# Local attention: norms repeated by copies, sums of squares before the transposes, weighing in 32-column tiles

## The edit

The repeating matmuls of the norms and the split of `rn` into two parts go; SyncE issues 16 copies in each sequence, each of one row of `rn` to 32 rows of a new buffer `rep`, and VectorE multiplies by that. The sums of squares come ahead of the transposes of z, which now wait for the clipped sums, since both use `bank_m`. A weighing takes four heads, in tiles of 32 columns: the sums of weights into `bank_7`, then the two halves of the heads into `bank_o`; the columns of w_v and the rows of w_o are ordered on the host to fit. The inversion of the sums of weights and the product with it are done twice a sequence, not four times.

```diff
+            def period(p, par):
+                s = p + 1
+                if live(s):
+                    sp.wait_ge(s_["rnorm"], count(s, 1))
+                    if live(s - 1):
+                        sp.wait_ge(s_["normed"], count(s - 1, 4, 3))
+                    for u in range(4):
+                        for j in range(4):
+                            sp.dma_start(g["rep"][u][32 * j:32 * j + 32, :], g["rn"][32 * u + j:32 * u + j + 1, :].unsqueeze(1).broadcast_to([1, 32, T])
+                                         ).then_inc(s_["rep_in"][u // 2], 16)
+
+            periods(sp, period)
...
             def transpose_z(s):
                 pe.wait_ge(s_["z_in"], count(s, 1))
 
-                if live(s - 3):
-                    pe.wait_ge(s_["mT"], count(s - 3, 1))
-                elif live(s - 2):
-                    pe.wait_ge(s_["ssq"], count(s - 2, 1))
-                elif live(s - 1):
-                    pe.wait_ge(s_["hT_psum"], count(s - 1, 2, 1))
+                if live(s - 1):
+                    pe.wait_ge(s_["ssq"], count(s - 1, 1))
...
             def project_v(s, i, par):
-                if i == 0:
-                    pe.wait_ge(s_["normed"], count(s, 4, 3))
-                if i == 1:
-                    pe.wait_ge(s_["v"], count(s, 2, 0))
+                if i == 0 and live(s - 2):
+                    pe.wait_ge(s_["logd"], count(s - 2, 2, 1))
+                elif i == 1 or live(s - 1):
+                    pe.wait_ge(s_["v"], count(s, 2, i - 1))
...
-                if live(s + 1):
-                    pe.wait_ge(s_["hT_psum"], count(s + 1, 2, 1))
+                if live(s - 2):
+                    pe.wait_ge(s_["mT"], count(s - 2, 1))
                 else:
-                    pe.wait_ge(s_["mT"], count(s - 2, 1))
+                    pe.wait_ge(s_["hT_psum"], count(s, 2, 1))
...
-            def repeat_norms(s, pair):
-                pe.wait_ge(s_["rn_lo"], count(s, 1))
-
-                if pair == 1:
-                    pe.wait_ge(s_["normed"], count(s, 4, 1))
-                elif live(s - 1):
-                    pe.wait_ge(s_["v"], count(s - 1, 2, 1))
-                for i in range(2):
-                    dst, rep = bank_7[:, i * T:(i + 1) * T], g["head_rep_r"][:, (2 * pair + i) * 128:(2 * pair + i + 1) * 128]
-                    nc.tensor.matmul(dst, rep, g["rn_hi"][:], start=True, stop=False)
-                    last = nc.tensor.matmul(dst, rep, g["rn_lo"][:], start=False, stop=True)
-                last.then_inc(s_["rep_mm"], 1)
...
-            def weigh(s, c, par):
-
-                pe.wait_ge(s_["p"], count(s, 2, c // 2))
-                if c == 0:
-                    pe.wait_ge(s_["v"], count(s, 2, 1))
-                if c > 0 or live(s - 1):
-                    pe.wait_ge(s_["oT"], count(s, 4, c - 1))
-                for den in range(2):
+            def weigh(s, group, par):
+
+                pe.wait_ge(s_["p"], count(s, 2, group))
+                pe.wait_ge(s_["v"], count(s + 1 if live(s + 1) else s, 2, 1))
+                if group > 0 or live(s - 1):
+                    pe.wait_ge(s_["oT"], count(s, 2, group - 1))
+
+                def head_tiles(dst, lhs, first):
                     for kt in range(2):
-                        for a in range(2):
-                            h = 2 * c + a
-                            src = g["probs"][:, h, 192:320] if kt else g["probs"][:, h, 0:192]
-                            lhs = g["ones"][:] if den else g["v"][par][:, kt, h * DB:(h + 1) * DB]
-                            dst = bank_o[64 * a:64 * a + 64, den * T + (128 if kt else 0):den * T + (256 if kt else 192)]
-                            last = nc.tensor.matmul(dst, lhs, src, start=(kt == 0 and den == 0), stop=(kt == 1),
-                                                    skip_group_check=True)
-                last.then_inc(s_["o_mm"], 1)
+                        for j in range(4):
+                            src = g["probs"][:, 4 * group + j, 192:320] if kt else g["probs"][:, 4 * group + j, 0:192]
+                            last = nc.tensor.matmul(dst[32 * j:32 * j + 32, (128 if kt else 0):(256 if kt else 192)], lhs(kt, j), src,
+                                                    start=(kt == 0 and first), stop=(kt == 1), skip_group_check=True)
+                    return last
+
+                def v_of(half):
+                    def lhs(kt, j):
+                        at = ((2 * group + half) * 4 + j) * 32
+                        return g["v"][par][:, kt, at:at + 32]
+                    return lhs
+
+                head_tiles(bank_7[:, 0:T], lambda kt, j: g["ones"][:], True).then_inc(s_["den_mm"], 1)
+                head_tiles(bank_o[:, 0:T], v_of(0), True)
+                head_tiles(bank_o[:, T:2 * T], v_of(1), False).then_inc(s_["o_mm"], 1)
...
-                if live(p):
-                    repeat_norms(p, 1)
                 if live(p - 2):
-                    weigh(p - 2, 2, par)
+                    weigh(p - 2, 1, par)
                 if live(p + 1):
                     project_qk(p + 1, 2, 1 - par)
                 if live(p - 1):
                     score_t(p - 1, 0, 1 - par)
-                if live(p - 2):
-                    weigh(p - 2, 3, par)
                 if live(p):
                     project_v(p, 0, par)
                 if live(p + 1):
                     project_qk(p + 1, 3, 1 - par)
                 if live(p):
                     project_v(p, 1, par)
+                if live(p + 1):
+                    sum_squares(p + 1)
                 if live(p + 2):
                     transpose_z(p + 2)
                 if live(p):
                     score(p, 1, par)
-                if live(p + 1):
-                    sum_squares(p + 1)
                 if live(p - 1):
                     weigh(p - 1, 0, 1 - par)
                 if live(p + 2):
                     project_qk(p + 2, 0, par)
                 if live(p - 1):
                     score_t(p - 1, 1, 1 - par)
-                    weigh(p - 1, 1, 1 - par)
-                if live(p + 1):
-                    repeat_norms(p + 1, 0)
                 if live(p - 2):
                     project_out(p - 2, 0, par)
...
             def apply_norms(s, pair, par):
 
-                dve.wait_ge(s_["rep_mm"], count(s, 2, pair))
+                dve.wait_ge(s_["rep_in"][pair], 128 * count(s, 1))
                 dve.wait_ge(s_["summed"], 2 * count(s, 4, 2 * pair + 1))
                 if live(s - 2):
                     dve.wait_ge(s_["p_mm"], count(s - 2, 2, pair))
                 for side in range(2):
                     u = 2 * pair + side
                     nc.vector.tensor_tensor(g["heads"][par][u][:], g["unit"][u][:],
-                                            bank_7[:, side * T:(side + 1) * T].unsqueeze(1).broadcast_to([128, 2, T]),
+                                            g["rep"][u][:].unsqueeze(1).broadcast_to([128, 2, T]),
                                             ALU.mult).then_inc(s_["normed"], 1)
 
-            def set_oT(s, c, par):
-                dve.wait_ge(s_["invd"], count(s, 4, c))
-                if c == 0 and live(s - 2):
+            def set_oT(s, group, par):
+                dve.wait_ge(s_["invd"], count(s, 2, group))
+                dve.wait_ge(s_["o_mm"], count(s, 2, group))
+                if group == 0 and live(s - 2):
                     dve.wait_ge(s_["out_mm"], count(s - 2, 2, 1))
-                nc.vector.tensor_tensor(g["oT"][par][:, c, :], bank_o[:, 0:T], g["inv_den"][:], ALU.mult).then_inc(s_["oT"], 1)
+                nc.vector.tensor_tensor(g["oT"][par][:, 2 * group:2 * group + 2, :], bank_o[:].rearrange("p (h t) -> p h t", h=2),
+                                        g["inv_den"][:].unsqueeze(1).broadcast_to([128, 2, T]), ALU.mult).then_inc(s_["oT"], 1)
...
-                    set_oT(p - 2, 2, par)
+                    set_oT(p - 2, 1, par)
                 if live(p):
                     apply_norms(p, 1, par)
                 if live(p + 1):
                     rotate(p + 1, 2)
-                if live(p - 2):
-                    set_oT(p - 2, 3, par)
                 if live(p - 3):
                     half_stats(p - 3)
                 if live(p + 1):
                     rotate(p + 1, 3)
+                if live(p + 1):
+                    clip_squares(p + 1)
                 if live(p):
                     row_max(p, 1, par)
-                if live(p + 1):
-                    clip_squares(p + 1)
                 if live(p):
                     cut_max(p, par)
                 if live(p - 1):
                     set_oT(p - 1, 0, 1 - par)
                 if live(p + 2):
                     rotate(p + 2, 0)
-                if live(p - 1):
-                    set_oT(p - 1, 1, 1 - par)
...
-                    act.wait_ge(s_["rn_lo"], count(s - 1, 1))
+                    for pair in range(2):
+                        act.wait_ge(s_["rep_in"][pair], 128 * count(s - 1, 1))
```

(68 more changed lines are left out.)

## What the kernel has to compute

```python
h = shift_token(x)
q, k, v = jnp.split(h @ wqkv, 3, axis=-1)      # 8 heads of 64
q = l2norm(q) * qs
k = l2norm(k) * ksc
q, k = rotary_xpos(q, k)
o = local_attention(q, k, v)                   # windows of 64 and the window before
x = x + o @ wo
...
def l2norm(t):
    return t / jnp.clip(jnp.linalg.norm(t, axis=-1, keepdims=True), 1e-12)
```

## The kernel as it stood

| What | Value |
|---|---|
| Time, median of 3 | 2611.49 us (2610.95 to 2611.55) |
| Profiled execution: its own time, span | 2613.31 us, 2611.7 us |
| Share of the span: TensorE, VectorE, ScalarE, GpSimd | 91%, 63%, 53%, 37% |
| Busy in 1000 to 1100 us (local attention, layer 1): TensorE, VectorE, ScalarE, GpSimd | 100.00, 66.75, 48.64, 33.31 us |
| Granted TensorE clock there, share of full speed | 1.00 |
| Busy in 900 to 1100 us: weighing (L925, its four kinds), norms repeated (L851, L852) | 65.5 us, 20.3 us |
| One square (L1169), one half of a rotation (L1057, L1058) | 594 ns, 690 ns, 681 ns |
| One clip of the sums of squares (L1064) | 415 ns |

### Its profile

How to read it: one execution, slowest core, us unless ns; L and a number is a source line. 1 busy time by engine, 2 the same in 40 slices (tenths; PEclk the granted TensorE clock), 3 DMA queues, 4 the chain that set the end, 5 groups by cost and what they waited for, 6 DMA issues and landing times. The chain is left out here.

```text
span 2611.7 us, 82084 instructions
## 1 busy us (share of the span) xinstructions
PE 2368.1 (91%) x29440; PEld 1841.1 (70%) x29440; DVE 1640.1 (63%) x3922; ACT 1387.4 (53%) x2865; POOL 966.5 (37%) x1608
## 2 busy tenths in 40 slices
PE   5999999999857999999999949769999999999599
PEld 3666666666635777777877739757787777777499
DVE  3666766666635666666666627556666666666276
ACT  2666666666633555445544438635554455554276
POOL 2445444544423333333333205433333333333055
PEclk7999999999987999999999979879999999999899
DMA  3000000000010000000000001100000000000001
GB/s 101 2 1 0 0 0 0 0 0 0 1 33 1 2 1 0 0 0 0 0 0 0 1 14 31 51 1 2 1 0 0 0 0 0 0 0 1 15 27 38
DMA packets 31913, 21.15 MB, mean 8 GB/s; under 512 B 3484, under 2 KB 29896, under 8 KB 31688
## 3 DMA queue, kind: packets, MB, share of 16 engines
q1 hardware_dynamic: 31816, 19.86, 2.5%
HBM read 10.94 MB, written 8.39 MB: 7 GB/s over the span
## 5 line engine op out<-in xcount | busy, mean ns | idle before, releaser
L757 POOL TENSOR_TENSOR b_unit<-b_rot_c,b_rot_s 128x256 f32<-128x256 f32 x512 | 364.0, 732 | 742.7 <-DVE b_rot_s L1058 538.2
L555 DVE TENSOR_REDUCE a_row_max<-quad 128x2 f32<-128x256 f32 (+1 forms) x512 | 261.2, 552 | 141.2 <-PE quad L446 141.1
L276 POOL TENSOR_SCALAR_AFFINE_SELECT a_probs<-a_probs 128x256 f32<-128x256 f32 x512 | 199.8, 408 | 322.1 <-ACT a_probs L649 322.0
L1157 ACT ACTIVATE b_log_den<-bank 128x256 f32<-128x256 f32 x256 | 98.7, 385 | 392.0 <-PE bank L925 390.8
L1057 DVE TENSOR_TENSOR b_rot_c<-bank,b_tab_c 128x512 f32<-128x512 f32 x256 | 176.6, 690 | 195.6 <-ACT b_sq_all L1169 195.6
L1082 DVE TENSOR_TENSOR b_oT<-bank,b_inv_den 128x256 f32<-128x256 f32 x256 | 108.8, 425 | 261.5 <-ACT b_inv_den L1161 261.5
L649 ACT ACTIVATE a_probs<-quad 128x768 f32<-128x768 f32 x256 | 206.6, 807 | 104.3 <-PE quad L422 100.2
L1169 ACT ACTIVATE b_sq_all<-bank 128x512 f32<-128x512 f32 x256 | 152.0, 594 | 198.6 <-PE bank L815 190.4
L1021 DVE TENSOR_REDUCE b_row_max<-quad 128x4 f32<-128x512 f32 (+1 forms) x256 | 198.9, 819 | 85.9 <-PE quad L877 85.9
L1150 ACT ACTIVATE b_probs<-quad 128x1280 f32<-128x1280 f32 x128 | 158.5, 1238 | 129.3 <-PE quad L907 129.2
L925 PE MATMUL bank<-b_probs,b_v 128*64 128x192 f32 (+1 forms) x2048 | 195.6, 312 | 5.7 <-DVE b_oT L1082 5.7
(11 more groups left out here) (181 smaller groups left out, 6429.5 us busy)
## 6 DMA issues: line engine op xcount, KB each, us to landing
out<-c_res SPq DMA_DIRECT2D x64, 128.0 KB, 1.8
xa<-L_attn_x_dram SPq DMA_DIRECT2D x32, 128.0 KB, 2.1
a_sel_raw<-a_sel_dram SPq DMA_DIRECT2D x1, 1024.0 KB, 6.4
b_sq_all<-b_w_qk_dram SPq DMA_DIRECT2D x2, 512.0 KB, 3.9
c_w<-c_w_dram SPq DMA_DIRECT2D x2, 342.0 KB, 2.9
b_rope<-b_rope_dram SPq DMA_DIRECT2D x1, 512.0 KB, 3.5
b_sq_all<-b_w_v_dram SPq DMA_DIRECT2D x2, 256.0 KB, 4.1
b_w_o<-b_w_o_dram SPq DMA_DIRECT2D x2, 256.0 KB, 3.4
```

The costliest lines, as they stand in the source:

```text
L276: nc.gpsimd.affine_select(out=diag, in_=diag, pattern=[[0, 2], [1, 128]], compare_op=ALU.is_ge, fill=0.0, base=0, channel_multiplier=-1).t ...
L555: nc.vector.tensor_reduce(row_maxs[par][:, i, h:h + 2], pair_s[:, :, cols], AX.X, ALU.max).then_inc(max_set, 1)
L757: nc.gpsimd.tensor_tensor(g["unit"][u][:, half, :], g["rot_c"][u % 2][:, half, :], g["rot_s"][u % 2][:, 1 - half, :], ALU.add).then_inc(s_ ...
```

## Measured

The kernel now needs 16.4% more time.

The changed kernel takes 3040.47 us (median of 4, 3037.01 to 3042.81) against 2611.52 us before in the same comparison: a ratio of 1.1638, 95% interval 1.162 to 1.1656. It is slower by 429 us. From the first to the last inversion of the norms in layer 1 the sequences of before come 22.24 us apart (799.9 to 1489.4 us, 31 steps), those of after 28.94 us (803.2 to 1700.3 us): 6.70 us more, and 64 times that is 429 us. The whole loss is in this stage, the same amount in each sequence.

What follows compares the result with a forecast made beforehand. TensorE, busy without a gap in the local attention, was taken to bound the kernel: 1.2 (norms) + 1.0 (weighing) - 0.6 (hole) = 1.6 us a sequence, times 64 about 102 us, giving 2510 us. Range 2435 to 2595, 8 in 10.

Steps and rivals of the forecast that it cites:

- the one on the copies: SyncE's 16 copies a sequence: at least 0.42 us an issue, about 7 us; first eight some 6 us after the norms.
- just hidden: VectorE's multiplication by the copied norms follows a rotation that ends late, so the copies' time was expected not to show.
- The price of an issue: Each copy issued by SyncE takes at least 0.42 us, so 16 take about 7 us.
- Other tiles and other order: Local attention: weighing in 32-column tiles gains about 1.0 us a sequence; sums before the transposes cost a 0.6 us hole.
- Fewer matmuls: TensorE no longer repeats the norms: 0.58 us a pair, a gain of about 1.2 us a sequence.
- The hole ahead of the transposes: Transposes of z wait for the clipped sums: about 2.5 us against some 1.9 us of other work, near 0.6 us lost.
- the scores' 41 ns: Rate of the scores' passes with 32 rows; by it the weighing's 96 new passes cost 3.9 us, taken as 4.0.
- the 62 ns of the sums of squares: Rate of 256-column passes into 32 columns; 3.75 us for the weighing by columns, 6.0 us by passes in the slower case.
- the 78 ns a pass of the old tiles: Old weighing on TensorE: 16 passes in 1.24 us, 4.96 us a sequence, called no better than one after the other.
- The way to the other side: Weighing 1.0 us longer, late copies adding 1.5 us to the 0.6 us hole: net loss 1.9 us a sequence; slower 0.18.

## Afterwards

### Why the prediction was wrong

The prediction was faster, 2510 us in a range of 2435 to 2595. The kernel takes 3040.47 us, 429 us more than before. The step that failed is the one on the copies: the first eight were to be there some 6 us after the norms, at 0.42 us for an issue and about 2 us for a landing, and "just hidden" behind other work. In the run they were there 11.3 us after the norms, and TensorE waited for them.

**The main cause.** The norms arrive late, because every copy reads one row of SBUF 32 times and all eight rows that one product needs give out their bytes through one way at about 27 GB/s. The norms were ready at 1151.75 us and the first eight copies at 1163.03, 11.3 us later; TensorE stood idle for 5.7 us of it and then ran its scores at 1.2 GHz, 3.9 us for what had taken 1.95 us. Idle time and lower clock together are 7.7 us in that sequence. With all copies made but not waited for (the product took the norms of the sequence before) the kernel took 2534.86 us: the lateness costs 506 us, and what is left of the change gains 80 us on the 2614.59 us of before in that comparison. With the same number of copies of the same size, but each from 32 different rows, it took 2590.38 us; with 512 bytes in each packet instead of 1 KB, 2622.28 us in one run; with neighbouring copies from rows 64 apart, 2656.12 us; from rows 32 apart, 3039.1 us, no gain. So neither the issue nor the number of packets was the cause, but the way out of SBUF that the source rows share. The Trainium skill, SBUF - State Buffer, Door 1: The DMA port swizzle, states this sharing: rows 0 to 3 and 32 to 35 lie on one port, rows 64 apart on different ones, and a port moves about 27.2 GB/s; the runs agree, with 32 KB in 1.2 us.

**The price of an issue** was also low. 0.42 us was the length of one issue at the start of the kernel; these copies follow one another at 0.63 us when nothing holds them up. Eight of them and a landing of 1.9 us are 6.3 us after the first issue, near the 6 us forecast. With copies of that pace, each from 32 different rows, TensorE still waited 0.85 us a sequence for the product: they aren't quite hidden even so.

**Other tiles and other order: right. Fewer matmuls: overrated.** With the copies alone undone, and the norms repeated by matmuls again, the kernel took 2570.06 us, 1.7% faster than before. The weighing fell from 4.96 to 3.54 us a sequence, a gain of 1.4 us where 1.0 was forecast: 96 passes at 37 ns, near the scores' 41 ns; the 62 ns of the sums of squares were for passes of 256 columns, not 160. The hole ahead of the transposes, forecast at 0.6 us, is 0.64 us. The prediction called the 78 ns a pass of the old tiles of 64 columns no better than one after the other. That reading was wrong, though the sum didn't use it: passes of f32 operands over the whole array come to 135 ns for 160 columns (the row stands in the last section). Of the gain of 1.2 us from the removed matmuls less than half was seen: the kernel without them and without a wait for the copies is 35 us faster than the one with them (2534.86 against 2570.06 us), 0.55 us a sequence. Of the missing 0.65 us, 0.2 lie in TensorE's wait for ScalarE to empty the bank of V's projection, which is 0.2 us a sequence with these matmuls and 0.4 without; the rest stays open.

**The way to the other side** that the prediction gave, to 2735 us, named late copies, but gave them 1.5 us a sequence and put the rest on slow tiles. The tiles were fast; the lateness was 7.9 us a sequence (506 us over 64 sequences), and 2735 us was far too little for it.

### What to carry to other kernels

A copy that repeats one row over many partitions isn't priced by its bytes at the usual rate, nor by its issue: look at which source rows are in flight together, since what shares a way out of SBUF comes one after the other (here 27 GB/s, 1.2 us for 32 KB). Before a result is sent round by copies, lay the time from the source being ready to its use, in the order of the queues, against all copies in a row, at a pace from copies of the same kind; the trace of before had none, and then the range has to say so. When a busy engine loses work, its other waits grow (here the one for V's bank, from 0.2 to 0.4 us a sequence), and a long idle time of TensorE can cost more than itself (here 5.7 us, with 3.9 us at the lower clock behind them).

### What the runs showed of the hardware

- Source rows: 32 reads of one row, 1 KB each, take about 1.2 us (27 GB/s); neighbouring copies from rows 32 apart don't overlap (issue 1.07 us in the median, landing 5.4 us), those from rows 64 apart do (0.59 us, 2.7 us), and spread over 32 rows a copy lands in 1.9 us.
- Copies that kept the DMA engines busy for 67% of the time didn't slow VectorE or ScalarE beside them: with them, unwaited for, the two halves of a rotation, the product with the norms and a square took 690, 681, 684 and 600 ns, and without copies, with the norms by matmuls, 690, 681, 684 and 598 ns (900 to 1400 us).
- GpSimd's sum of two halves (b_unit) is longer in all kernels with copies, 775 to 779 ns in the mean against 732 ns, also where the copies take 10% of the DMA engines' time (777 ns). Two such sums took 1.80 us where they overlapped VectorE's product of two operands from SBUF (1163.80 us of the changed kernel), and 1.42 us where that product read one of them from PSUM (1045.84 us of the kernel before).
- Tiles of 64 and of 32 columns both paid for f32 matmuls. Whole-array passes of 256 columns are in the first layer of the kernel before, at a granted clock of 1.00:

```profile
300.22 1.03 PE L354 MATMUL bank<-a_xT,a_w_qk 128*128 128x256 f32 x4
```

  Less the last one's 0.38 us, that is 0.217 us a pass, 135 ns for 160 columns. In tiles of 64 columns a pass of 160 columns on average took 78 ns (16 in 1.24 us), in tiles of 32 columns 37 ns. The Trainium skill, TensorEngine Tiling (Array Packing), Theoretical Speedup, gives up to twice for 64 and up to four times for 32 columns; here it was about 1.7 and 3.6 times. The projections of the local attention, at 0.12 us for 256 columns, are another kind: their operands are split into two fp32r parts, and each matmul appears as one instruction.
- After 5.7 us without matmuls the granted clock was 0.50 of full speed for the next 3.9 us.
